# Identity added to the convolution kernel rows, predicated copy over x in place, and an SBUF-to-SBUF path for the last channels

### Which function is being tuned?

```python
# layer 0: one long causal convolution for each channel, then a time mask
K = 2.0 * einsum('hn,hnl->hl', Ct, exp(P)).real              # (64 channels, 1024 lags)
y = irfft(rfft(x, 2048) * rfft(K, 2048)[None])[..., :1024]
y = y + x * D[:, None]
x = x + y * (arange(1024)[None, :] < length[:, None])[:, None, :]
# layer 1: for each batch row, the weights of its session, over the channels
h = einsum('bct,bch->bht', x * cmask[:, :, None], W_sess[session]) + b_sess[session][:, :, None]
h = gelu(h, approximate=False)
out = einsum('bht,hs->bst', h, W2) + b2[None, :, None]
x = x + out * (arange(1024)[None, :] < seq_lens[:, None])[:, None, :]
```

### Which lines change?

A one is added to the entry of lag 0 of every row of lags (where D already goes), so the product is `x + y`. The mask becomes an integer tile made once, and VectorE copies the product over `xin` where the mask holds; `yst` and all additions of GpSimd in stage 1 are gone. `xin` has six slots in place of four, and a slot is loaded again when its store has landed. For the two last channels, the batch rows of the first two tiles go from `xin` to `xc` within SBUF; channels 48 to 61 are loaded from DRAM once the stores of all earlier pairs have landed. The loop of stage 1 is written out. The eight unused matmuls and stage 2 stay as they are.

```diff
-        xin = sb("xin", [P, PG, 2, DUOS, P])
+        xin = sb("xin", [P, XRING, 2, DUOS, P])
+        keep = sb("keep", [P, 2, DUOS * P], I32)
...
+        def move_part(queue, h, g, n):
+            row = C - 2 + h
+            to = xc[row:row + C + 1:C, n, :].rearrange("b (m v t) -> b m v t", v=2, t=P)[:, :, g ^ h, :]
+            queue.dma_start(to, xin[g * B + 2 * n:g * B + 2 * n + 2, (PAIRS - 1) % XRING, h]
+                            ).then_inc(direct_rows[n], 16)
+
+        def finish_part(queue, h, g):
+            queue.wait_ge(y_done, C - 1 + h)
+            move_part(queue, h, g, 0)
+            store_part(queue, PAIRS - 1, h, g)
+            move_part(queue, h, g, 1)
...
-            body(0)
-            with eng.Fori(1, BODIES - 2) as i:
+            for i in range(BODIES):
                 body(i)
-            body(BODIES - 2)
-            body(BODIES - 1)
...
@@ sync
-            store_channel(BODIES - 1, PG - 1, 0)
-            sp.wait_ge(last_added, 1)
-            store_part(sp, PAIRS - 1, PG - 1, 1, 0, y_last)
...
-            load_rows(sp, 0, slice(EARLY, C), late_rows)
+            for h in range(2):
+                finish_part(sp, h, 0)
+            for n in range(XRING):
+                sp.wait_ge(y_stored[n], stores_of(n, PAIRS))
...
@@ gpsimd
+            nc.gpsimd.tensor_scalar(dplace[:, :, RAD - 1], dplace[:, :, RAD - 1], unit[:], None, ALU.add
+                                    ).then_inc(d_ready, 1)
...
-                    nc.gpsimd.tensor_tensor(own, own, xin[:, k // 2, k % 2], ALU.add
-                                            ).then_inc(x_added, 1)
...
@@ scalar
-                need(act, x_added, i * GROUP + 2 * (k - PG + 1))
+                slot = (i * PG + k) % XRING
+                need(act, y_stored[slot], 64 * ((i * PG + k) // XRING))
...
+            finish_part(act, 0, 1)
+            for n in range(XRING):
+                act.wait_ge(y_stored[n], stores_of(n, PAIRS - 1))
+            for b in range(2):
+                load_rows(act, b, slice(EARLY, C - 2), late_rows)
+            finish_part(act, 1, 1)
...
@@ vector
-            nc.vector.tensor_copy(duo_t[:], duo_i[:])
...
+                    TS(keep[:, n], duo_i[:].rearrange("p m t -> p (m t)"), limit[:, n:n + 1], None, ALU.is_lt
+                       ).then_inc(limit_done, 1)
...
-                need(dve, y_stored[(k // 2) % 2], i * 128 + 64 * (k // 4))
-                nc.vector.scalar_tensor_tensor(
-                    yst[:, (k // 2) % 2, k % 2].rearrange("p m t -> p (m t)"), duo_t[:].rearrange("p m t -> p (m t)"),
-                    limit[:, k % 2:k % 2 + 1], ps_y[:, k % 4, ::-1],
-                    ALU.is_lt, ALU.mult).then_inc(y_done, 1)
+                nc.vector.copy_predicated(
+                    xin[:, (i * PG + k // 2) % XRING, k % 2].rearrange("p m t -> p (m t)"), keep[:, k % 2],
+                    ps_y[:, k % 4, ::-1]).then_inc(y_done, 1)
...
-            TT(yst[:, 1, 1], yst[:, 1, 1], xin[:, PG - 1, 1], ALU.add).then_inc(last_added, 1)
...
@@ tensor
                 if k == 0:
                     pe.wait_ge(early_rows, 32)
                     pe.wait_ge(late_rows, 32)
+                    pe.wait_ge(direct_rows[0], 64)
+                elif k == 2:
+                    pe.wait_ge(direct_rows[1], 64)
```

More of the change, by code:

```diff
@@ L33 @@
 EARLY = C - 16
+XRING = 6
 ZRING = 4
@@ L75, in build_program @@
         len1_i = sb("len1_i", [P, 1], I32)
-        duo_t = sb("duo_t", [P, DUOS, P], F16)
         limit = sb("limit", [P, 2])
@@ L117, in build_program @@
         gelu_first = sb("gelu_first", [P, 1])
-        xin = sb("xin", [P, PG, 2, DUOS, P])
+        xin = sb("xin", [P, XRING, 2, DUOS, P])
+        keep = sb("keep", [P, 2, DUOS * P], I32)
+        unit = sb("unit", [P, 1])
         wf = sb("wf", [P, GROUP, T])
@@ L125, in build_program @@
         xf = sb("xf", [P, 2, 2, CH * B])
-        yst = sb("yst", [P, 2, 2, DUOS, P])
         xc = sb("xc", [P, PG, T])
@@ L177, in build_program @@
         tables_done = sem("tables_done")
-        x_loaded = [sem(f"x_loaded{n}") for n in range(PG)]
+        x_loaded = [sem(f"x_loaded{n}") for n in range(XRING)]
         w_loaded = [sem(f"w_loaded{n}") for n in range(PG)]
@@ L189, in build_program @@
         y_done = sem("y_done")
[L190 to L193, removed]
+        unit_done = sem("unit_done")
+        d_ready = sem("d_ready")
+        y_stored = [sem(f"y_stored{n}") for n in range(XRING)]
+        direct_rows = [sem(f"direct_rows{n}") for n in range(2)]
         xc_loaded = [sem(f"xc_loaded{n}") for n in range(PG)]
@@ L211, in load_rows, with store_part, stores_of, bodies_of @@
                             ).then_inc(done, 16)
-        def store_part(queue, q, k, h, g, done):
-            queue.dma_start(chunk_rows(xcd, q, h, g), yst[g * B:(g + 1) * B, k % 2, h]).then_inc(done, 16)
+        def store_part(queue, q, h, g):
+            queue.dma_start(chunk_rows(xcd, q, h, g), xin[g * B:(g + 1) * B, q % XRING, h]
+                            ).then_inc(y_stored[q % XRING], 16)
+        def move_part(queue, h, g, n):
[8 more added lines that the diff above has]
+            move_part(queue, h, g, 1)
+        def stores_of(n, pairs):
+            return 64 * len(range(n, pairs, XRING))
         block = ctx.enter_context(nc.Block())
-        def bodies_of(eng, body):
-            body(0)
-            with eng.Fori(1, BODIES - 2) as i:
+        def bodies_of(body):
+            for i in range(BODIES):
                 body(i)
-            body(BODIES - 2)
-            body(BODIES - 1)
         def makes(i):
@@ L270, in store_kernels @@
                              krow[:]).then_inc(k_stored, 16)
[L272 to L275, removed]
             def store_y(i, k):
                 for h in range(2):
-                    store_channel(i, k, h)
+                    sp.wait_ge(y_done, i * GROUP + (2 * k + h + 1))
+                    for g in range(2):
+                        store_part(sp, i * PG + k, h, g)
             def load_first_x(k):
@@ L323, in body1 @@
                         sp.wait_ge(tables_done, 1)
-                        for n in range(2):
-                            sp.wait_ge(y_stored[n], 64 * (EARLY // 4))
+                        for n in range(XRING):
+                            sp.wait_ge(y_stored[n], stores_of(n, EARLY // 2))
                         load_rows(sp, 0, slice(0, EARLY), early_rows)
-            bodies_of(sp, body1)
+            bodies_of(body1)
             store_y(BODIES - 1, PG - 2)
-            store_channel(BODIES - 1, PG - 1, 0)
-            sp.wait_ge(last_added, 1)
-            store_part(sp, PAIRS - 1, PG - 1, 1, 0, y_last)
-            sp.wait_ge(y_stored[0], 64 * (PAIRS // 2))
-            sp.wait_ge(y_stored[1], 64 * (PAIRS // 2) - 32)
-            sp.wait_ge(y_last, 32)
-            load_rows(sp, 0, slice(EARLY, C), late_rows)
+            for h in range(2):
+                finish_part(sp, h, 0)
+            for n in range(XRING):
+                sp.wait_ge(y_stored[n], stores_of(n, PAIRS))
             def load_pair(q):
@@ L392, in _ @@
             angles(pool, nc.gpsimd, 0)
+            pool.wait_ge(in_d, 64)
+            pool.wait_ge(unit_done, 1)
+            nc.gpsimd.tensor_scalar(dplace[:, :, RAD - 1], dplace[:, :, RAD - 1], unit[:], None, ALU.add
+                                    ).then_inc(d_ready, 1)
             pool.wait_ge(krow_done, 1)
@@ L410, in body1 @@
                     pool.wait_ge(in_ws, 32)
[L411 to L415, removed]
-                    nc.gpsimd.tensor_tensor(own, own, xin[:, k // 2, k % 2], ALU.add
-                                            ).then_inc(x_added, 1)
+                for k in range(PG):
+                    pool.wait_ge(y_done, i * GROUP + (2 * k + 1))
                     if k == 0 and decays_left(i):
                         decay_arguments(nc.gpsimd, bass.ds(i * GROUP + 2 * GROUP, GROUP), mag_arg[1])
[L420 to L429, removed]
+                    if i > 0:
+                        pick_weights(i - 1, k)
+            bodies_of(body1)
             for k in range(PG):
@@ L443, in load_x @@
             def load_x(i, k):
-                need(act, x_added, i * GROUP + 2 * (k - PG + 1))
+                slot = (i * PG + k) % XRING
+                need(act, y_stored[slot], 64 * ((i * PG + k) // XRING))
                 for h in range(2):
                     for g in range(2):
-                        act.dma_start(xin[g * B:(g + 1) * B, k % PG, h], chunk_rows(x, i * PG + k, h, g)
-                                     ).then_inc(x_loaded[k % PG], 16)
+                        act.dma_start(xin[g * B:(g + 1) * B, slot, h], chunk_rows(x, i * PG + k, h, g)
+                                     ).then_inc(x_loaded[slot], 16)
             act.dma_start(ai[:], a_imag).then_inc(in_ai, 16)
@@ L507, in body1 @@
                         act.wait_ge(tables_done, 1)
-                        for n in range(2):
```

(28 more changed lines are left out.)

### Where does the old version spend its time?

One profiled execution on the slowest core, in us unless ns is written; L12 is line 12 of the kernel. 1 busy time (PEld: TensorE's weight loads), 2 busy tenths in 40 slices (PEclk: granted clock), 3 DMA queues, 4 the chain that ended last, 5 costly groups with the idle time before them and its releaser, 6 DMA issues.

```text
span 422.0 us, 7775 instructions
## 1 busy us (share of the span) xinstructions
PE 392.9 (93%) x2264; PEld 255.1 (60%) x2264; DVE 320.2 (76%) x541; ACT 237.2 (56%) x321; POOL 215.3 (51%) x217
## 2 busy tenths in 40 slices
PE   2089999999999999999999999998999999999995
PEld 1058777887887887888788788783232323333331
DVE  6867997978978978988888785542577787778776
ACT  3565547547547547556556543520766656666662
POOL 3303243555545544644644545553366766676665
PEclk9999999999999999999999999999999999999999
DMA  2298797898898898798898897836199999989994
GB/s 62 64 272 196 228 344 222 254 336 266 222 312 236 218 336 265 193 323 232 231 320 250 234 331 219 254 81 172 25 281 291 269 265 277 292 267 268 279 309 170
DMA packets 92318, 101.99 MB, mean 242 GB/s; under 512 B 9087, under 2 KB 75783, under 8 KB 92295
## 3 DMA queue, kind: packets, MB, share of 16 engines
q1 hardware_dynamic: 60150, 85.79, 69.0%
q10 hardware_dynamic: 32144, 15.92, 13.8%
HBM read 67.84 MB, written 33.85 MB: 241 GB/s over the span
## 4 chain that ended last, share of the span: by engine, by line
PE 79%; DMA 10%; DVE 6%; issue 1%; SPq 1%; ACT 1%; ACTq 0%; POOL 0%; DVEq 0%
PE ps_y L818 34%; PE ps_y L870 14%; PE ps_t L878 12%; PE ps_y L827 7%; PE ps_y L815 6%; PE ps_t L771 6%; DMA wf<-kr 3%; DMA xin<-in_x 2%; DMA xc<-xcd 2%; DMA kr<-krow 1%; DVE z L756 1%; DMA xcd<-yst 1%; PE ps_k L778 1%; DMA ld<-in_L_cond_log_dt 1%; ACTq L447 0%
## 5 line engine op out<-in xcount | busy, mean ns | idle before, releaser
L416 POOL TENSOR_TENSOR yst<-yst,xin 128x512 f32<-128x512 f32 x63 | 82.4, 1321 | 82.6 <-DVE yst L694 81.0
L818 PE MATMUL ps_y<-wh,xh 128*128 128x384 f32 (+2 forms) x320 | 113.1, 353 | 1.3 <-DVE wl L689 1.1
L531 ACT ACTIVATE wf<-ps_y,cols 128x512 f32<-128x512 f32 x128 | 77.5, 688 | 59.4 <-PE ps_y L870 59.3
L818 PE MATMUL ps_y<-wh,xl 128*128 128x384 f32 (+2 forms) x320 | 104.3, 326 | 0.0
L818 PE MATMUL ps_y<-wl,xh 128*128 128x384 f32 (+2 forms) x320 | 103.7, 324 | 0.0
L437 POOL TENSOR_TENSOR z<-z,xc 128x512 f32<-128x512 f32 x63 | 80.0, 1270 | 43.9 <-DVE z L756 43.8
L473 ACT COPY xf<-ps_t 128x1024 f32<-128x1024 f32 x32 | 32.5, 1015 | 100.2 <-PE ps_t L771 100.0
L818 PEld LDWEIGHTS ps_y<-wh,xh 128*128 128x128 f32 x320 | 60.2, 188 | 31.4 <-issue 27.6
L689 DVE TENSOR_TENSOR wl<-wf,wh 128x896 fp32r<-128x896 f32 x64 | 72.7, 1141 | 3.1 <-ACT wh L490 2.9
L756 DVE SCALAR_TENSOR_TENSOR z<-ps_t,b_col,tmask 128x512 f32<-128x512 f32 x64 | 47.7, 746 | 36.0 <-PE ps_t L878 36.0
L401 POOL TENSOR_TENSOR wb<-ws,cols (+1 forms) x64 | 39.3, 615 | 66.1 <-issue 33.4
(11 more groups left out here) (124 smaller groups left out, 348.5 us busy)
## 6 DMA issues: line engine op xcount, KB each, us to landing
wf<-kr SPq DMA_DIRECT2D x31, 1024.0 KB, 7.7
xcd<-yst SPq DMA_DIRECT2D x127, 128.0 KB, 5.2
out<-z SPq DMA_DIRECT2D x31, 512.0 KB, 5.2
xc<-xcd SPq DMA_DIRECT2D x30, 512.0 KB, 4.3
xin<-in_x ACTq DMA_DIRECT2D x116, 128.0 KB, 5.5
xin<-in_x SPq DMA_DIRECT2D x12, 128.0 KB, 3.2
wf<-kr SPq DMA_DIRECT2D x2, 512.0 KB, 5.0
ws<-in_L_cond_W_sess SPq DMA_DIRECT2D x2, 256.0 KB, 10.2
```

The source lines that it names most:

```text
L416: nc.gpsimd.tensor_tensor(own, own, xin[:, k // 2, k % 2], ALU.add).then_inc(x_added, 1)
L531: nc.scalar.activation(hid[:, k % 4, b, :], ps_h[:, k % 2, b, :], ACT.Gelu, bias=cols[:, k // 2, b:b + 1]).then_inc(hid_done, 1)
L818: last = nc.tensor.matmul(dst, v[:, xs, h, cols], lags(w, (2 * k + h) % 4, c, duos), start=(c == 0 and t == 0), stop=False)
```

### What were the times without the change?

| what | value |
|---|---|
| time, median of 3 runs | 425.96 us (423.19 to 428.07) |
| the profiled execution: time, span | 423.74 us, 422.0 us |
| PE busy | 392.9 us, 93% |
| DVE busy | 320.2 us, 76% |
| ACT busy | 237.2 us, 56% |
| POOL busy | 215.3 us, 51% |
| granted TensorE clock | 0.999 of full speed |
| HBM traffic | 241 GB/s over the span |

### What was predicted before the run?

The prediction took TensorE to bound stage 1, busy 60.00 us in 60. From 425.96 us it took 1.7 us at the change of stage and 0.3 us at the start: 424.0 us, range 420.8 to 427.2 us.

### Did it help?

Change in run time: -0.7%.

| | before | after |
|---|---|---|
| median of 14 runs each | 424.33 us | 421.33 us |
| lowest to highest | 422.47 to 428.07 | 420.65 to 423.97 |
| profiled execution: time, span | 423.74, 422.0 us | 422.04, 420.3 us |
| DVE busy | 320.2 us | 298.5 us |
| POOL busy | 215.3 us | 119.3 us |

The ratio is 0.993, with a 95% interval of 0.991 to 0.9949: the change takes off 2.2 to 3.8 us. (The three runs ahead of the prediction had a median of 425.96 us; 14 runs give 424.33 us.)

What follows compares the result with a forecast made beforehand.

Steps and rivals of the forecast that it cites:

- The additions on POOL are hidden: Stage 1: TensorE is busy 60.00 of 60 us, so taking the additions off POOL shortens no wait of TensorE.
- The unused matmuls cap the gain at the 1.68 us in front of stage 2: Change of stage: eight kept matmuls hold TensorE to 292.24 us, so of 4 us only the idle 1.68 us can go.
- The data stand ready at about 290 us: Before stage 2: mask at 286.2 us plus one transfer of 3 to 4 us has the data ready at about 290 us.
- the cast gives at best 0.3 us: Start: the 0.42 us cast moves behind the path to the second group of kernel rows, gaining at best 0.3 us.
- A predicated copy might cost twice as much and make VectorE the bound: Stage 1 evictions: at twice 0.76 us DVE passes TensorE by about 0.1 us each, about 432 us; slower by over 1%: 0.10.
- they cost nothing, as said: Start: the two mask instructions fall where DVE waits for ACT.
- The sum: Whole kernel: 425.96 us less 1.7 us at the change of stage and 0.3 us at the start gives 424.0 us.

### Why was the prediction right?

**The main cause.** The change saves 3.0 us at the median (interval 2.2 to 3.8), and its main cause is the 1.76 us that it takes out between the two stages: the time from the end of the last product to the first product of stage 2 falls from 8.72 to 6.96 us. Putting back only the loads of the last channels from DRAM made it 7.72 us. So 1.00 us is the addition of the last channel, which took 0.89 us on VectorE between mask and store, and the other 0.76 us is the path inside SBUF with the earlier loads.

**"The additions on POOL are hidden": right for their time.** With 63 additions of the same size put back on a tile of their own (82.3 us of GpSimd time) the kernel took 421.20 us, against 421.33 us without them. VectorE's instructions get slower beside them, and TensorE, the bound of this stage, is busy for 60.00 us in 60 either way. That the loads of x no longer wait for additions was not tested by itself; what it may be worth is told under the start-up.

**"The unused matmuls cap the gain at the 1.68 us in front of stage 2": right.** They take 7.03 us in both kernels, and after the change stage 2 starts as they end. With five in place of eight TensorE waited 1.93 us for a transfer and stage 2 began 0.57 us earlier, so it was the matmuls that set the start. The kernel took 421.02 us, no clear gain; in its trace the granted clock fell to 0.50 for the first products, and the first output product of stage 2 came 0.56 us later than with eight.

**"The data stand ready at about 290 us": too early, and it cost nothing.** With five matmuls the data came 6.39 us behind the last product, which is 291.6 us on the clock of the kernel before (285.21 + 6.39). The estimate counted the mask and one transfer. The transfer took 3.24 us, as assumed. Not counted was the order of the issues in ACT's queue: the move (the transfer from `xin` to `xc`) of the last channel stands behind two moves and a store of the channel before and behind two loads of late rows, and each issue takes 0.5 to 1.5 us. The profile puts the start of the two loads at 286.14 us, 0.04 us after a store had landed, but by the code they wait only for the stores of earlier pairs. The move was issued at 287.35 us, some 2 us after the end of the last mask (285.27 us). The eight matmuls hid this too.

**The start-up, "the cast gives at best 0.3 us": the time was there, but it did not reach the products, and stage 1 got shorter by something else.** The row of kernels of the second group is made at 22.08 us instead of 22.65 us. Of these 0.57 us, 0.24 us was there before the place of the cast (earlier products start at 16.40 instead of 16.64 us), so the missing cast gave 0.33 us. PE's timeline, first of the kernel before, then of the kernel after, shows what became of it:

```profile
34.27 1.04 PE L771 MATMUL ps_t<-ident,xin 128*128 128x128 f32 x8
...
43.34 0.40 PE L845 MATMUL ps_k<-onehot,bs 8*128 8x64 f32 x2 [0.64 <-DMA b_col<-in_L_cond_b]
...
61.03 1.09 PE L771 MATMUL ps_t<-ident,xin 128*128 128x128 f32 x8 [0.74 <-DMA xin<-in_x]
68.97 1.04 PE L771 MATMUL ps_t<-ident,xin 128*128 128x128 f32 x8
```

```profile
33.92 1.04 PE L778 MATMUL ps_t<-ident,xin 128*128 128x128 f32 x8
...
44.10 0.40 PE L852 MATMUL ps_k<-onehot,bs 8*128 8x64 f32 x2 [1.76 <-DMA b_col<-in_L_cond_b]
...
60.61 1.04 PE L778 MATMUL ps_t<-ident,xin 128*128 128x128 f32 x8
68.48 1.04 PE L778 MATMUL ps_t<-ident,xin 128*128 128x128 f32 x8
```

At 34 us the kernel after is 0.35 us ahead. Then TensorE waits for a small load (`b_col`), 1.76 us instead of 0.64 us, and is 0.76 us behind; in the four traces of kernels with six slots it gets past this load at 43.37 to 44.10 us, never before the 43.34 us of the kernel before. It comes out ahead at 61 us only, where the kernel before waits 0.74 us for `x` and the kernel after doesn't. From there the lead of 0.49 us stays as it is to the end of stage 1 (0.48 us). So the size of this term came out right by luck: the wait for `x` that went away is no part of the prediction.

Why it went away is open. With its loop written out the kernel before waited 0.66 us for `x` at 269.88 us, and none of the four traces with six slots has such a wait. The load behind those 0.66 us was issued at 255.68 us, 0.03 us after an addition of GpSimd had ended, so the additions may have held it back; the change removes that dependence and adds two slots at once, and no run parts them. Stage 1 ended at 285.21 and 284.77 us in the two traces without the change, and at 284.73, 284.45, 284.34 and 283.99 us in the four with it; the means differ by 0.6 us, the single traces scatter as much.

**"A predicated copy might cost twice as much and make VectorE the bound": it costs 740 ns, against 742 ns for the masked multiply.** The way to the slower side was not there. The two instructions that make the new mask ran at 27.35 us, 0.88 us together, and the work of VectorE behind them still waited 0.29 us for ScalarE, so they cost nothing, as said.

**The sum** was 2.0 us of gain (1.7 between the stages and 0.3 at the start), and 3.0 us was measured, with 2.2 us as the lower end of its interval: the sum is a little too small. The two profiled spans differ by 1.7 us and the lowest times by 1.8 us (422.47 and 420.65 us), near the sum. Part of the 3.0 us is in how the 14 runs of the kernel before fell: 6 of them lie above 425.5 us, and of 35 later runs of the same kernel only 5 did, with a median of 423.55 us. The kernel after with the spare additions, run beside these, was faster by a factor of 0.9947, which is 2.2 us. Where the slower ones among those runs lose their time is open, as the kernel has one trace, and of a quick run. The clock seems to have a part in it: of the 35 runs, the six with the lowest mean granted clock (0.990 to 0.994) had a median of 425.82 us and the others 423.48 us, but one of 427.1 us had a clock of 0.999. It is not the loop, since with it written out the kernel before took 423.97 us and 3 of its 12 runs lay above 426 us. The time itself was forecast too high, 424.0 for 421.33 us, mostly since it started from 425.96 us, the median of the first three runs, 1.6 us above that of 14.

### What carries over to other kernels?

Take each removed instruction to the place where its result is waited for last: of 64 additions here the engine time of 63 was worth nothing and the last one was worth 1.00 us. Look also at what else the result is waited for, as a load into the same buffer. Behind a shorter chain look for what else holds the engine, here fillers of 7.03 us, and do not shorten these without looking at the granted clock. A buffer that is computed in place and stored from is free only when its store has landed; in this kernel six slots hide that, and with four it took 456.35 us, 7% more than the kernel before beside it (424.68 us).

### What did the runs show of the hardware?

- A VectorE instruction that reads and writes SBUF in float32 (`nearest`, 128x256) takes 354 ns at the median in the kernel after, and 1272 ns when GpSimd's additions run beside it (1262 ns in the kernel before). Others change less: the subtraction `wl` (128x896) goes from 1083 to 1153 ns, and the predicated copy out of PSUM takes 741 ns in both. The Trainium skill (SBUF — State Buffer, section SBUF: two separate sides) says that VectorE and GpSimd have one pair of ports in common, which one of them holds for a whole instruction while the other waits. The trace agrees: beside the additions, `nearest` starts at 109.54 us while an addition runs (109.28 to 110.66 us), and ends at 110.81 us, 0.15 us after it.
- In the one trace with five unused matmuls, the granted clock of TensorE fell to 0.50 behind them and 1.93 us of idle time. It stayed at 1.00 behind eight and 1.68 us of idle time in the kernel before.
- The predicated copy of 128x512 float32 out of PSUM, read backwards, with an int32 mask, costs VectorE 740 ns: no more than the masked multiply with a float16 table, 742 ns.
